# Two-layer transformer kernel: output groups change banks, an early ScalarE copy, values and router in one product, GpSimd fills moved to layer 0

## The edit

1. The first half of the last pair's output product is written to bank 0 and waits for the exponentials of unit 30; the second half is written to bank 6 and waits for the scaling of pair 6. Before, the banks were 6 and 0.
2. In pair 1 ScalarE copies the turned exponentials of unit 3 before it takes the exponentials of unit 4, not behind them.
3. Values and router logits of layer 1 come from one product of 136 columns (12 products in place of 24), in banks 4 and 5. ScalarE copies the logits to SBUF between two of its roots, and scales the values of two tiles before the router's exponential and of the other two behind the features. The products without a reader in that place go from 2 to 7.
4. GpSimd fills V1, SPLIT and the padding of PN during layer 0's last pair, not at the start of layer 1.

```diff
-WARM_FEATURES = 2
+WARM_FEATURES = 7
...
             pool.wait_ge(vo1_copied, 1)
-            nc.gpsimd.tensor_scalar(WV1H[:], WVR[:, 0:P], 1.0, 1.0, ALU.mult, ALU.mult)
-            chain(nc.gpsimd.tensor_scalar(RTH[:], WVR[:, P:P + E], 1.0, 1.0, ALU.mult, ALU.mult))
-            nc.gpsimd.tensor_tensor(WV1L[:], WVR[:, 0:P], WV1H[:].bitcast(F32), ALU.subtract)
-            nc.gpsimd.tensor_tensor(RTL[:], WVR[:, P:P + E], RTH[:].bitcast(F32), ALU.subtract).then_inc(weights_split, 1)
+            chain(nc.gpsimd.tensor_scalar(WVRH[:], WVR[:], 1.0, 1.0, ALU.mult, ALU.mult))
+            nc.gpsimd.tensor_tensor(WVRL[:], WVR[:], WVRH[:].bitcast(F32), ALU.subtract).then_inc(weights_split, 1)
+            pool.wait_ge(q_split, PAIRS)
+            pool.wait_ge(o_scaled, 1)
+            clear_values(pool)
+            pool.wait_ge(s_ready, UNITS)
+            clear_features(pool)
             pool.wait_ge(inv_ready, PAIRS)
...
-            pe.wait_ge(o_scaled, PAIRS - 1)
-            last_outputs(0, 6)
+            pe.wait_ge(exp_ready, UNITS - 1)
+            last_outputs(0, 0)
             turn(UNITS - 1)
             inverse_sums()
             project_out(PAIRS - 2)
-            pe.wait_ge(exp_ready, UNITS)
-            last_outputs(1, 0)
+            pe.wait_ge(o_scaled, PAIRS - 1)
+            last_outputs(1, 6)
...
-                exps(c)
-                copy_turned(c - 1)
+                if n == 1:
+                    copy_turned(c - 1)
+                    exps(c)
+                else:
+                    exps(c)
+                    copy_turned(c - 1)
...
-                nc.vector.tensor_tensor(OT[:, cols(t)], PS[:, 6 * (1 - half), cols(t % 2)], RT[:, cols(t)],
+                nc.vector.tensor_tensor(OT[:, cols(t)], PS[:, 6 * half, cols(t % 2)], RT[:, cols(t)],
                                         ALU.mult).then_inc(o_scaled, 1)
...
+        VR = PS[:, 4:6, :].rearrange("p b (h c) -> p (b h) c", c=2 * P)
...
             for t in range(TILES):
-                for k, (xs, w) in enumerate(((XH2, RTH), (XH2, RTL), (XL2, RTH))):
-                    last = nc.tensor.matmul(PS[:, 4, t * E:(t + 1) * E], xs[:, cols(t)], w[:], start=(k == 0), stop=(k == 2))
-            last.then_inc(logits, 1)
-            for t in range(TILES):
-                for k, (xs, w) in enumerate(((XL2, WV1H), (XH2, WV1H), (XH2, WV1L))):
-                    last = nc.tensor.matmul(PS[:, 5, cols(t)], xs[:, cols(t)], w[:], start=(k == 0), stop=(k == 2))
-            last.then_inc(v_ready, 1)
+                for k, (xs, w) in enumerate(((XL2, WVRH), (XH2, WVRH), (XH2, WVRL))):
+                    last = nc.tensor.matmul(VR[:, t, 0:P + E], xs[:, cols(t)], w[:], start=(k == 0), stop=(k == 2))
+            last.then_inc(vr_ready, 1)
...
             pe.wait_ge(shifted, 1)
+            pe.wait_ge(v_copied, 2)
...
+            def copy_values(t):
+                nc.scalar.activation(V1[:, t, :, 0:HD], VR[:, t, 0:P].rearrange("p (h d) -> p h d", d=HD), ACT.Copy,
+                                     scale=RSTD2[:, t:t + 1]).then_inc(v_copied, 1)
...
             root_of_variance(TILES - 2)
+            act.wait_ge(vr_ready, 1)
+            nc.scalar.activation(LR[:], VR[:, :, P:P + E], ACT.Copy).then_inc(logits, 1)
             root_of_variance(TILES - 1)
             nc.scalar.activation(WARM[:, 4:5], WARM[:, 0:1], ACT.Exp)
+            act.wait_ge(cleared, 4)
+            act.wait_ge(rstd2_ready, 1)
+            for t in range(2):
+                copy_values(t)
             act.wait_ge(shifted, 1)
             nc.scalar.activation(LG[:], LG[:], ACT.Exp).then_inc(expd, 1)
             features(0)
             features(1)
-            act.wait_ge(v_ready, 1)
-            act.wait_ge(cleared, 3)
-            act.wait_ge(rstd2_ready, 1)
-            for t in range(TILES):
-                last = nc.scalar.activation(V1[:, t, :, 0:HD], PS[:, 5, cols(t)].rearrange("p (h d) -> p h d", d=HD),
-                                            ACT.Copy, scale=RSTD2[:, t:t + 1])
-            last.then_inc(v_copied, 1)
+            for t in range(2, TILES):
+                copy_values(t)
...
-            lg = PS[:, 4, 0:TILES * E].rearrange("p (t e) -> p t e", e=E)
+            lg = LR[:]
...
+        def clear_values(pool):
+            nc.gpsimd.memset(V1[:], 0.0).then_inc(cleared, 1)
+            nc.gpsimd.memset(SPLIT[:], 0.0).then_inc(cleared, 1)
+            pool.wait_ge(cleared, 1)
+            nc.gpsimd.memset(V1[:, :, :, HD:HD + 1], 1.0).then_inc(cleared, 1)
+
+        def clear_features(pool):
+            nc.gpsimd.memset(PN[:, :, :, :, FEAT:SLOT].rearrange("p t b h f -> p (t b h) f"), 0.0).then_inc(cleared, 1)
```

More of the change, by code:

```diff
@@ L103, in program @@
         XL2 = sb("XL2", [P, S], F32R)
-        RTH = sb("RTH", [P, E], F32R)
-        RTL = sb("RTL", [P, E], F32R)
         WVO1 = sb("WVO1", [P, 2, P])
-        WV1H = sb("WV1H", [P, P], F32R)
-        WV1L = sb("WV1L", [P, P], F32R)
+        WVRH = sb("WVRH", [P, P + E], F32R)
+        WVRL = sb("WVRL", [P, P + E], F32R)
         WQKH = sb("WQKH", [P, 2 * FB, P], F32R)
@@ L130, in program @@
         sync0, gpsimd0, tensor0, scalar0, vector0 = layer0(
-            nc, whole, PS, ident, causal, CONST, X1, XS, XH2, XL2, RTH, RTL, WVO1, WV1H, WV1L, WQKH, WQKL, WARM,
+            nc, whole, PS, ident, causal, CONST, X1, XS, XH2, XL2, WVO1, WVRH, WVRL, WQKH, WQKL, WARM,
             IOTA1, SLOT1, CR, EPS, W1F, W2F, w_in, consts1, inverse_dram,
             x, smalls, w_qkv, w_o, w_rkv, w_qk1, w_vo1, w1, w2, norm2, added, stats2_ready, xh2_ready, xl2_ready)
-        sync1, gpsimd1, tensor1, scalar1, vector1 = layer1(
-            nc, whole, PS, ident, causal, CONST, X1, XS, XH2, XL2, RTH, RTL, WVO1, WV1H, WV1L, WQKH, WQKL, WARM,
+        sync1, gpsimd1, tensor1, scalar1, vector1, clear_values, clear_features = layer1(
+            nc, whole, PS, ident, causal, CONST, X1, XS, XH2, XL2, WVO1, WVRH, WVRL, WQKH, WQKL, WARM,
             IOTA1, SLOT1, CR, EPS, W1F, W2F, w_in, consts1, gate_dram, place_dram, out, norm2, added,
@@ L146, in _ @@
             def _(pool):
-                gpsimd0(pool)
+                gpsimd0(pool, clear_values, clear_features)
                 gpsimd1(pool)
@@ L163, in _, with layer0 @@
                 vector1(dve)
-def layer0(nc, whole, PS, ident, causal, CONST, X1, XS, XH2, XL2, RTH, RTL, WVO1, WV1H, WV1L, WQKH, WQKL, WARM,
+def layer0(nc, whole, PS, ident, causal, CONST, X1, XS, XH2, XL2, WVO1, WVRH, WVRL, WQKH, WQKL, WARM,
            IOTA1, SLOT1, CR, EPS, W1F, W2F, w_in, consts1, inverse_dram,
@@ L283, in sync, with gpsimd @@
             expert_weights(E - 1)
-        def gpsimd(pool):
+        def gpsimd(pool, clear_values, clear_features):
             chain = Chain(pool, pool_own)
@@ L845, in layer0, with layer1 @@
         return sync, gpsimd, tensor, scalar, vector
-def layer1(nc, whole, PS, ident, causal, CONST, X1, XS, XH2, XL2, RTH, RTL, WVO1, WV1H, WV1L, WQKH, WQKL, WARM,
+def layer1(nc, whole, PS, ident, causal, CONST, X1, XS, XH2, XL2, WVO1, WVRH, WVRL, WQKH, WQKL, WARM,
            IOTA1, SLOT1, CR, EPS, W1F, W2F, w_in, consts1, gate_dram, place_dram, out, norm2, added,
@@ L897, in layer1 @@
         LG = sb("LG", [P, TILES, E])
+        LR = sb("LR", [P, TILES, E])
         LX = sb("LX", [P, TILES])
@@ L929, in layer1 @@
             sem, ("spread2_ready", "eps_ready", "spread2_added", "rstd2_ready", "xs_ready"))
[L930 to L933, removed]
+        own, cleared, vr_ready, logits, shifted, expd, sc_ready, sc_turned, left_copied, sct_copied = map(
+            sem, ("own1", "cleared1", "vr_ready", "logits", "shifted", "expd", "sc_ready", "sc_turned", "left_copied", "sct_copied"))
+        pj_ready, squared, summed, std_ready, pj_normed, v_copied, feats_turned, feats_out = map(
+            sem, ("pj_ready", "squared", "summed", "std_ready", "pj_normed", "v1_copied", "feats_turned",
                   "feats_out"))
@@ L985, in turn_features @@
                 if u == 0:
-                    pe.wait_ge(cleared, 1)
+                    pe.wait_ge(cleared, 4)
                 if u % 2 == 0:
@@ L989, in turn_features @@
                 if u == 2:
-                    pe.wait_ge(v_copied, 1)
+                    pe.wait_ge(v_copied, TILES)
                 elif u > 2:
@@ L1531, in vector @@
                                         ALU.add).then_inc(res_ready, 1)
+        def clear_values(pool):
[5 more added lines that the diff above has]
+            nc.gpsimd.memset(PN[:, :, :, :, FEAT:SLOT].rearrange("p t b h f -> p (t b h) f"), 0.0).then_inc(cleared, 1)
         def gpsimd(pool):
-            pool.wait_ge(added, PAIRS - 1 + TILES)
-            nc.gpsimd.memset(PN[:, :, :, :, FEAT:SLOT].rearrange("p t b h f -> p (t b h) f"), 0.0).then_inc(cleared, 1)
             pool.wait_ge(eps_ready, 1)
@@ L1539, in gpsimd @@
             nc.gpsimd.tensor_tensor(RSTD2[:], RSTD2[:], POWER[:], ALU.pow).then_inc(rstd2_ready, 1)
[L1540 to L1543, removed]
```

(2 more changed lines are left out.)

## What the kernel has to compute

```python
x = L0_attn_x                                    # (8, 512, 128) f32
xn = layernorm(x)
# layer 0: 16 heads of 64, softmax(q k^T / (64*64*16)) v, heads joined, times WO
# and a token-shifted gate: sigmoid(xr Wr) * (relu(xk Wk)^2 Wv)
x = x + attn0(xn) + ffn0(xn)
xn = layernorm(x)
# layer 1 attention: q and k per head (16 heads of 16 features) are normalised,
#   scaled and shifted; features are all squares and products of pairs, so that
#   phi(q).phi(k) is the square of a dot product; causal; v has 8 columns a head
# layer 1 experts: scores = softmax(xn router_w^T); each of 8 experts takes its
#   129 best tokens, gelu MLP of 512, gated by the score, scattered back
x = x + attn1(xn) + moe(xn)
```

## The kernel as it stood

| what | value |
|---|---|
| median, lowest, highest of 3 runs | 199.74, 198.06, 219.4 us |
| the profiled execution: its own time, and the span from its first to its last instruction | 198.34 us, 196.6 us |
| spans of the eight cores | 195.8 to 196.6 us |
| granted TensorE clock, both dies | 0.996 of full speed |
| busy share of the span: TensorE, VectorE, ScalarE, GpSimd | 95%, 73%, 65%, 36% |
| the chain of work that ended last, by engine | TensorE 76%, VectorE 10%, ScalarE 5%, DMA 3%, issue 3% |

### Profiler output for the unedited kernel

How to read it: one execution, slowest core, us unless ns; L and a number is a source line. 1 busy time by engine, 2 the same in 40 slices (tenths; PEclk the granted TensorE clock), 3 DMA queues, 4 the chain that set the end, 5 groups by cost and what they waited for, 6 DMA issues and landing times.

```text
span 196.6 us, 4339 instructions; the slowest of 8 cores (195.8 to 196.6 us)
## 1 busy us (share of the span) xinstructions
PE 186.1 (95%) x1651; PEld 124.8 (63%) x1651; DVE 143.6 (73%) x316; ACT 128.4 (65%) x285; POOL 70.0 (36%) x78
## 2 busy tenths in 40 slices
PE   6899997999999999999999999997999999899993
PEld 6866663565654746457476467874465584799982
DVE  2677785698897988978777748999997674665541
ACT  3368857588677587765766644879799682376530
POOL 6099980020000000000502013667856860598000
PEclk9999999999999999999999999999999999999999
DMA  5860001604114050230502600000650001747001
GB/s 102 249 253 5 0 0 38 128 2 113 51 32 133 1 163 0 54 110 3 163 0 60 213 0 2 3 2 15 203 216 0 3 0 15 207 105 110 3 0 53
DMA packets 8101, 13.81 MB, mean 70 GB/s; under 512 B 1536, under 2 KB 2304, under 8 KB 8080
## 3 DMA queue, kind: packets, MB, share of 16 engines
q1 hardware_dynamic: 8080, 13.53, 25.2%
HBM read 13.20 MB, written 0.32 MB: 69 GB/s over the span
## 4 chain that ended last, share of the span: by engine, by line
PE 76%; DVE 10%; ACT 5%; DMA 3%; issue 3%; SPq 0%; DVEq 0%
PE PS L426 12%; PE PS L384 10%; PE PS L398 9%; PE PS L1011 6%; PE PS L1026 5%; PE PS L1107 4%; DMA WRAW<-w_qkv 3%; PE PS L1095 3%; DVE NMAX L701 3%; PE PS L446 3%; PE PS L1082 2%; PE PS L994 2%; PE PS L564 2%; PE PS L1124 2%; ACT PR L605 2%
## 5 line engine op out<-in xcount | busy, mean ns | idle before, releaser
L605 ACT ACTIVATE PR<-PS,NMAX 128x512 f32<-128x512 f32 x64 | 43.4, 684 | 24.0 <-DVE NMAX L701 23.8
L701 DVE TENSOR_REDUCE NMAX<-PS 128x2 f32<-128x1024 f32 x32 | 39.0, 1221 | 1.3
L712 DVE COPY PT<-PS 128x512 f32<-128x512 f32 x32 | 22.0, 687 | 11.6 <-PE PS L398 11.6
L384 PE MATMUL PS<-QK 64*128 64x512 f32 x192 | 30.0, 418 | 0.1
L426 PE MATMUL PS<-PT,V 128*64 128x512 f32 x112 | 27.3, 605 | 1.8 <-issue 1.5
L398 PEld LDWEIGHTS PS<-ident,PR 64*128 64x128 f32 x512 | 18.5, 139 | 16.5 <-issue 15.0
L1557 POOL TENSOR_TENSOR A<-A,causal 128x512 f32<-128x512 f32 x16 | 20.0, 1273 | 8.0 <-ACT A L1257 7.8
L398 PE MATMUL PS<-ident,PR 64*128 64x64 f32 x512 | 22.7, 228 | 0.2 <-ACT PT L613 0.2
L1257 ACT ACTIVATE A<-PS 128x768 f32<-128x768 f32 (+2 forms) x16 | 19.2, 1234 | 3.8 <-PE PS L1011 3.6
L613 ACT ACTIVATE PT<-PS 128x512 f32<-128x512 f32 x32 | 19.2, 599 | 2.7 <-PE PS L398 2.6
L342 POOL TENSOR_TENSOR KEY<-KEY 128x512 f32<-128x512 f32 x1 | 1.0, 1041 | 51.1 <-DVE KEY L799 51.1
(11 more groups left out here) (273 smaller groups left out, 346.5 us busy)
## 6 DMA issues: line engine op xcount, KB each, us to landing
W1F<-w SPq DMA_DIRECT2D x8, 256.0 KB, 3.9
W2F<-w SPq DMA_DIRECT2D x8, 256.0 KB, 4.4
GT<-gate_scratch SPq DMA_DIRECT2D x8, 256.0 KB, 6.7
POS<-place_scratch SPq DMA_DIRECT2D x8, 256.0 KB, 4.4
RT<-inverse_scratch SPq DMA_DIRECT2D x14, 128.0 KB, 3.7
WRAW<-w_qkv SPq DMA_DIRECT2D x2, 384.0 KB, 8.6
WRAW<-w_qkv SPq DMA_DIRECT2D x1, 512.0 KB, 7.5
WO<-w_o SPq DMA_DIRECT2D x1, 512.0 KB, 8.8
```

The source lines that it names most:

```text
L384: last = nc.tensor.matmul(PS[:, 2 * (c % 2) + s, :], QK[half, r, 0, qp, cols(i)], QK[half, r, 1, kp, :], start=(qp == 1), stop=(kp == 1))
L605: last = nc.scalar.activation(PR[:, c % 2, s, :], PS[:, 2 * (c % 2) + s, :], ACT.Exp, bias=NMAX[:, c % 2, s:s + 1], accum_out=RSUM[:, c // ...
L701: nc.vector.tensor_reduce(NMAX[:, c % 2, :], PS[:, b:b + 2, :], AX.X, ALU.max, negate=True).then_inc(max_ready, 1)
L712: nc.vector.tensor_copy(turned_half(n, i, 0), PS[:, 4, :].rearrange("p (k q) -> p k q", q=DH)).then_inc(ta_copied, 1)
```

## Timing with the edit

New time over old: 0.991, so faster.

The kernel after takes 197.69 us, the median of 16 runs (197.06 to 215.84); the kernel before, on the same occasion, 199.56 us, the median of 16 (198.06 to 219.4). The ratio is 0.991, with a 95% interval of 0.9891 to 0.993.

A forecast was written before the change was run, and what follows sets the result against it. TensorE was taken to bound the kernel in layer 0's last pair. The terms 0.7 + 0.2 - 0.1 gave 0.8 us (0.4%); set from the profiled 198.34 and fastest 198.06 us, the forecast was 197.7 us, range 196.5 to 199.5.

The forecast's parts named there:

- The last pair's first output half starts 0.7 us sooner: Layer 0's last pair: bank 0 is free before VectorE's scaling empties bank 6; the whole 0.7 us was counted as gain.
- The early copy gives TensorE 1.1 us: Pair 1: outputs of pair 0 start at 29.6 for 30.7; VectorE's wait for ScalarE's high part leaves 0.2 us.
- ScalarE's logit copy and value copies: Layer 1: value copies delay an exponential by about 0.2 us, costing 0 to 0.1; the logit copy can cost another 0.1.
- strongest way to a slower kernel: ScalarE's copies before the last root and router's exponential come late, delaying sort and scores by 1.5 us: about 199.2 us.
- The fills moved by GpSimd are worth 0: GpSimd's fills, moved from layer 1's start into layer 0: nobody waited for them, so 0.
- The product of values and router: Layer 1's start: 12 fewer products save TensorE about 1.2 us, but it waits for VectorE; five added products fill that: 0.

## Afterwards

### Why the prediction was right in its time and incomplete in its reasons

The kernel went from 199.56 to 197.69 us (ratio 0.991, 0.9891 to 0.993), and 197.7 us was forecast. The measured gain has two parts of similar size, and the prediction had only the first.

**The main causes.** First, the spans of typical cores fell by 0.9 us, of which the exchange of banks in the last pair is 0.7 to 0.8 and ScalarE's early copy 0.1 to 0.2. Second, TensorE's clock hardly ever falls at the start of layer 1 any more. Four cores with such a fall were traced, in the kernels with the banks alone and with the early copy alone: the granted clock went to half for 3.4 us, and the core's mean came out at 0.985 or 0.986, where other cores have 0.994 or more. In the kernel before, 52 of 472 cores have that mean, with a median span of 197.8 us for 196.1; since the kernel takes as long as its slowest core, it struck 36 of 59 executions. Those have a median of 199.56 us, the 23 others 198.54, and all together 199.47, so the falls cost the median 0.93 us. The first part shows in the executions without a fall: 198.54 us before, 197.80 in the 23 counted of the kernel after. There none of 184 cores has such a mean; one core of an execution that isn't counted (215.84 us) has 0.986. The five added products without a reader do that: with two in place of seven in the kernel after, 29 of 96 cores had fallen clocks again and the median was 198.60 us; with the GpSimd fills back in layer 1, one of 96, at 0.991; and with seven in place of two in the kernel before, none of 96.

**Step by step.**

- *The last pair's first output half starts 0.7 us sooner, since bank 0 is free before bank 6, and all of it reaches the end.* Right. With the banks alone, the distance from VectorE's last reciprocal of the sums to the first projection of layer 1 fell from 7.36 to 6.56 us, and the spans of cores without a fall from 196.1 to 195.4 us.
- *The early copy gives TensorE 1.1 us, and all but 0.2 are given back at VectorE's wait for ScalarE's high part.* Right, with 0.15 us for 0.2: the outputs started 1.07 us sooner relative to VectorE's copy, the wait stayed at 2.00 us, and with this part alone the distance between VectorE's first and last reciprocal of the sums shrank from 85.40 to 85.26 us, with a ratio of 1.0006 (0.9981 to 1.0031).
- *ScalarE's logit copy and value copies in front of the last root and the exponential cost 0 to 0.1 us.* It was 0: the first scores of layer 1 follow its first projection after 9.25 us with and without them. The exponential, for which a delay of 0.2 us was forecast, began 0.06 us behind VectorE's last step on the logits, for 0.03 before. The logit copy (0.20 us) fell in the time in which ScalarE waited for the last sum of squares. The forecast's strongest way to a slower kernel, a delay of 1.5 us by these copies, did not happen.
- *The fills moved by GpSimd are worth 0.* Right: put back, the kernel took 197.86 us with spans of 195.3.
- *The product of values and router shortens TensorE by 1.2 us where it waits anyway, and the five added products fill that gap: 0.* This is the step that failed. It is right for a core at full clock: with the merged product, the added products and the moved fills alone, typical spans were 196.2 us, for 196.1 before (the merging took 1.3 us off TensorE). But it put at nothing five products that keep the clock from falling, since it priced them by the time that they take alone. With these parts alone the kernel took 198.51 us for 199.47, ratio 0.9964 (0.9942 to 0.9986), and no core's clock fell, for 52 of 472 before.

**Why the time was met all the same.** In part by luck, and by a sum that doesn't close. The forecast says that it sets the new time from the profiled execution (198.34) and the fastest one (198.06), not from the median of 199.74. Its gain of 0.8 us taken off those gives 197.5 and 197.3 us; the 197.7 that it names starts from 198.5, for which it shows no working. That base happens to be the median of the kernel before in executions without a fall, 198.54 us, and the kernel after is nearly always in that condition. The profiled execution had no core with a fall. The one of 198.06 us has no clocks on record, but every counted execution of the kernel before with such a core took 199.33 us or more. The prediction doesn't name the clock as a reason for its choice. Against the median of 199.56 a gain of 0.8 us would have given 198.8 us, 1.1 us too much. There was a hint: the times 198.06 and 199.74 lay 1.7 us apart, and one profiled execution with all its clocks at 0.995 or above can't show what happens in six of ten.

**The clock.** In core 0 of the kernel with the exchange of banks alone, the granted clock was 1.00 until 126.6 us, 0.50 until 130.0, and 1.00 again. TensorE had come from 24 short products (8 and 128 columns), ran two wide ones without a reader, stood idle for 0.21 us, and was 0.3 us into its turns of the features. In the three other traced cores the fall came between 0.1 us before and 0.2 us after the turns began. The Trainium skill, "TensorE: Matmul & The Clock Gate", section "Part 1: The HAM clock gate", says that the array's clock has two states, 1.2 and 2.4 GHz, and depends on how busy the engine has been; the traces kept agree on the two levels, with 0.50 and 1.00 as the only ones that last. The Trainium skill, "TensorE: Matmul & The Clock Gate", section "A second HAM failure mode: psum-queue depth-cycling", tells of a kernel whose frequent short idle times between groups of products made the clock go to and fro. Here the clock fell once in a core, with no idle time above 0.22 us shown just ahead of the turns; that this idle time is the cause is not shown.

**What stays open.** Why one core falls and the next, with the same instructions 0.02 us apart, doesn't. The idle time just ahead of the turns doesn't decide alone: it is 0.21 us in the kernel with the banks alone (13 of 96 fallen), 0.42 in the kernel after (none of 184), 1.56 in that kernel with two products (29 of 96), and nothing in the kernel before with seven (none of 96). Two cores, one with the banks alone and one with the fills back, have a mean of 0.991 and spans of 198.3 and 198.4 us, about 3 us above the others, and neither is traced: what happened there is not known. How few added products would do wasn't tried.

### What to carry to other kernels

When a kernel on several cores has times in two groups, read the granted clock of every core in every execution before you cost a change: a rare fall in one core of nine becomes the common case for the slowest of eight. Price a product that nobody reads by the clock at the place where it stands, and put it in a wait that exists already: the five that cost nothing once the products were merged cost 0.7 us of span when they were added to the kernel before, and the ratio was 1.0005 though the clock no longer fell. A wait that an engine loses early, as TensorE did in pair 1, is worth only what the next wait on another engine leaves of it.

### What the runs showed of the hardware

- TensorE's clock fell in a stretch in which the engine is shown as busy nearly all the time (10.79 of the 11 us from 120 to 131 in the fallen core with the banks alone): from 1.00 to 0.50 for 3.4 us, which made the next stage 1.59 us late. The busy share doesn't tell short products from wide ones: a product of 8 columns has 0.25 us in the trace of the kernel before, and one of 512 columns 0.39. In 36 of 59 executions of the kernel before one to three of the eight cores have the mark of it, and the others do not.
- It left a plain mark in the mean clock of a core: 0.985 to 0.987 in nearly all fallen cores, 0.994 to 1.000 in the others, with nothing between but two cores at 0.991.
- With the narrow products merged and nothing in their place, falls were more frequent: 30% of the cores (29 of 96), for 11% in the kernel before (52 of 472) and 14% with the exchange of banks or the early copy alone (25 of 184).
